# The last expert layer of a fused network, split into two token sets

## The chip, the cores and the metric

One NeuronCore of a Trainium2 chip runs the whole network in one launch. Its engines are TensorE (PE), VectorE (DVE), ScalarE (ACT), GpSimd (POOL) and SyncE (SP); each works through its own instructions in order, and they wait for each other by semaphores. The metric is the device time of one execution in microseconds (us). The kernel before takes 1184.07 us, the median of three runs (1182.13 to 1184.41).

## The reference

Six layers, h of shape 128 x 48 x 128 (6144 tokens of width 128):

```python
h = tokenizer(x); h = concatenate([h, txt])            # 16 + 32 tokens a batch
h = h + selective_scan(layernorm(h))
h = h + top2_experts(layernorm(h))                      # 8 experts of 512
h = h + autocorrelation_attention(layernorm(h))         # this stage and the next are the case
# last layer: 8 experts of 256, each token goes to one
xf = layernorm(h);  logits = xf @ Wg + bg;  idx = argmax(logits)
y  = relu(xf @ W1[e] + b1[e]) @ W2[e] + b2[e]           # for e = idx of the token
out = h + y
```

## The kernel before

`attention` (L1679 on) works through the 6144 tokens in 16 turns of 384 (three tiles of 128 rows). Each turn normalises, projects, takes spectra, finds the best lags, mixes the values, and ends with a small two-layer network. It is software-pipelined: the function `turn(t, ...)` of each engine does the projections and correlation of turn t + 1, the values of turn t (`lag_weights`, `value_spectra`, `decomposed`), the small network and the residual of turn t - 1 (`hidden`, `output`, `result`, `result_turned`, `residual`, `normalised1`, `low_tokens`), and the routing of turn t - 2. Turns 2 to 11 are a hardware loop; the last ones are written out, each with less in it: turn 15 has no projections left, turn 16 has only the small network of 15 and the routing of 14, and turn 17 has only the routing of 15. The order of the calls in `turn` is the order on each engine.

The routing of a turn's tokens goes round several engines. `low_tokens` on DVE (L2278) writes the last part of the token rows; SP transposes them, three DMA transposes a turn (L1795); PE forms the `logits` (L2089 to L2091); DVE's `choose` picks the expert (L2286 to L2296); PE's `ranks` counts the places (L2097); DVE's `places` (L2302 to L2307) makes row numbers; and POOL's `send` scatters the three tiles to a DRAM buffer `rows1` with three indirect DMAs (L1848). In `rows1` each expert has a region. Two details matter: POOL computes the standard deviations of the next layer's norm in `deviation1` (L1840, L1842), behind `send` in its order, and DVE's `normalised1` waits for them.

After turn 17, DVE's `finish` reads the tokens per expert (`s_total`), computes where each expert's rows end (`params.tail`) and, for each of NT1 = 24 + 7 = 31 tiles of 256 rows, its expert and its first row (`s_tabled`, L2325 to L2341). SP then writes eight pads behind the experts' last rows (L1786), waits for these and for all sends, and the block ends with a barrier.

`routed_experts` is a block of its own with 31 tiles. For a tile SP reads its first row from the table (L2475), transposes 256 token rows by DMA into `xE` (L2479) and loads the other half of the rows, residual and token number, into `xr` (L2482). PE's `hidden` (seven matmuls, L2513 to L2519) fills a PSUM bank, ACT takes the Relu (L2503), DVE the low part `hl` (L2550), PE's `output` (two times seven matmuls, L2528 to L2533) fills another, DVE adds the residual into `og` (L2558), and POOL scatters the 256 rows to the output with two indirect DMAs (L2492). PE does `output` of tile i - 2 behind `hidden` of tile i. Three PSUM banks take the hidden values, three the outputs, and eight buffers each `xE`, `xr` and `og`.

The weights of the last layer are loaded at the attention's start, behind a wait for POOL's memsets (L2422, L263); ACT makes their fp16 high parts at the end of turn 13 (L270), and DVE the low parts in turn 17 (L2313). At the attention's start POOL gathers and mixes the rows of the layer before (L1824, L1831 to L1836), three tiles a turn, and DVE waits for them.

## Time and profile before

| | us |
|---|---|
| median of three runs | 1184.07 |
| the profiled execution | 1173.24 |
| its span | 1171.3 |
| attention, first gather to last send | 563.8 to 1055.6 |
| first to last scatter of the last layer | 1081.2 to 1164.2 |
| busy, whole span: PE, DVE, POOL, ACT | 788.6, 734.7, 563.7, 291.0 |

The times in the rows are microseconds from the start of the span of this one execution. An idle time in brackets ends where the row begins, and behind the arrow stands what ended it. Where a row has a count over one it stands for instructions merged. The profiled execution is 10.83 us shorter than the median of the timed runs.

### The profile page before, as it was taken

Reading aid. Unit: us, or ns where it says so; the run is one execution under the profiler, and the core shown is the slowest. Engines: PE = TensorE matmul, PEld = TensorE weight load, DVE = VectorE, ACT = ScalarE, POOL = GpSimd, SP = SyncE. Lnnn points to the kernel's source line nnn. Section 1 sums busy time; section 2 is a strip of 40 time slices with the busy share of each in tenths; the row PEclk is TensorE's granted clock in tenths of the full one; section 3 lists DMA queues with packets and bytes.
Section 4 is the critical chain, followed back from the end, with each engine's and each line's share of the span. In section 5 each row is a group of like instructions: output and inputs, shape, how many; then the busy total and the mean of one; then the engine's idle time right before and its main releaser. Section 6 shows DMA issues by size and latency. Waiting matters only on the chain. (4 is left out here: it accounts for less than half of the span.)

```text
span 1171.3 us, 21596 instructions
## 1 busy us (share of the span) xinstructions
PE 788.6 (67%) x6310; PEld 599.1 (51%) x6310; DVE 734.7 (63%) x2634; ACT 291.0 (25%) x507; POOL 563.7 (48%) x805
## 2 busy tenths in 40 slices
PE   1794701110787799996026989999989999833673
PEld 1784701110676688985012656556665666622563
DVE  3349557417665688886036889889888887551332
ACT  1342453543221132321001222222222223101221
POOL 3232453760587722222688557667763321121765
PEclk8997555555788999998558989999999899655997
DMA  8950060120277333331113011111110000014662
GB/s 213 329 159 1 1 201 9 35 57 0 62 198 202 85 78 83 75 82 47 32 46 90 21 35 44 38 47 34 48 36 20 30 26 21 23 35 128 149 139 56
DMA packets 146075, 88.35 MB, mean 75 GB/s; under 512 B 73657, under 2 KB 136981, under 8 KB 145471
## 3 DMA queue, kind: packets, MB, share of 16 engines
q1 hardware_dynamic: 132232, 63.21, 20.9%
q0 software_dynamic: 10752, 22.80, 6.6%
q10 hardware_dynamic: 2999, 1.19, 0.5%
q8 instruction: 49, 0.80, 0.3%
q14 instruction: 43, 0.35, 0.1%
HBM read 34.09 MB, written 38.64 MB: 62 GB/s over the span
## 5 line engine op out<-in xcount | busy, mean ns | idle before, releaser
L1246 POOL DMA_INDIRECT rows_in<-h,e_place x96 | 96.1, 1002 | 72.5 <-DVE e_place L1563 45.3
L1848 POOL DMA_INDIRECT rows<-a_row,a_place x48 | 48.1, 1001 | 164.1 <-DVE a_place L2307 148.7
L1977 PE MATMUL psum<-a_qkv,cst 96*96 96x512 f32 x224 | 111.5, 605 | 1.6 <-DVE a_qkv L2185 1.6
L1348 ACT ACTIVATE e_hh<-psum 128x1024 f16<-128x1024 f32 x62 | 63.5, 1024 | 189.3 <-PE psum L1416 186.9
L1824 POOL DMA_INDIRECT a_got<-rows_out,h_tok x96 | 96.2, 1002 | 28.2 <-issue 16.2
L1601 DVE SCALAR_TENSOR_TENSOR e_hl<-psum,e_hh 128x1024 f16<-128x1024 f32 x62 | 75.8, 1223 | 42.3 <-ACT e_hh L1348 42.2
L1430 PE MATMUL psum<-m_w2h,e_hh 128*128 x496 | 91.4, 220 | 0.0
L1431 PE MATMUL psum<-m_w2l,e_hh 128*128 x496 | 91.3, 220 | 0.0
L1432 PE MATMUL psum<-m_w2h,e_hl 128*128 x496 | 91.2, 220 | 0.0
L1996 PE MATMUL psum<-a_wqkv,a_xnT 128*96 128x512 f32 x128 | 71.7, 689 | 18.6 <-POOL a_row L1873 11.9
L2492 POOL DMA_INDIRECT out_dram<-x_og,x_xr x62 | 60.2, 972 | 48.4 <-DVE x_og L2558 33.4
L1363 PE MATMUL psum<-e_turn,h 128*128 128x128 f16 x96 | 12.4, 310 | 96.3 <-DVE h L1498 96.3
L1414 PE MATMUL psum<-e_xE,m_w1h 128*128 128x256 f16 x248 | 70.4, 284 | 0.0
L1415 PE MATMUL psum<-e_xE,m_w1h 128*128 128x256 f16 x248 | 70.4, 284 | 0.0
L1416 PE MATMUL psum<-e_xE,m_w1l 128*128 128x256 f16 x248 | 70.2, 283 | 0.0
L1409 PE MATMUL psum<-e_sel,e_b1s 128*128 x124 | 49.5, 399 | 27.2 <-DMA e_xE<-rows_in 17.8
L1255 POOL TENSOR_TENSOR e_ve<-e_mv,e_eps 128x2 f32<-128x2 f32 x62 | 15.8, 254 | 104.3 <-DVE e_mv L1615 104.1
L2550 DVE SCALAR_TENSOR_TENSOR x_hl<-psum,x_hh 128x512 f16<-128x512 f32 x31 | 21.4, 692 | 68.9 <-ACT x_hh L2503 68.9
L1363 PEld LDWEIGHTS psum<-e_turn,h 128*128 128x128 f16 x96 | 9.2, 140 | 98.3 <-DVE h L1498 73.9
L2058 PE MATMUL psum<-cst,a_pz 96*128 96x48 f32 x256 | 51.2, 283 | 0.0
L1635 DVE SCALAR_TENSOR_TENSOR e_og<-e_z,e_rs,e_bet 128x128 f32<-128x128 f32 x124 | 38.3, 350 | 20.6 <-POOL e_rs L1257 20.3
L1977 PEld LDWEIGHTS psum<-a_qkv,cst 96*96 96x96 f32 x224 | 33.0, 165 | 33.1 <-issue 21.4
(400 smaller groups left out, 2522.8 us busy)
## 6 DMA issues: line engine op xcount, KB each, us to landing
rows_in<-nothing SPq DMA_DIRECT2D x1, 7936.0 KB, 35.4
rows_out<-e_og SPq DMA_DIRECT2D x62, 128.0 KB, 1.8
x_xr<-rows SPq DMA_DIRECT2D x31, 132.0 KB, 2.3
img<-in_x_dram SPq DMA_DIRECT2D x2, 1728.0 KB, 8.8
img<-in_x_dram SPq DMA_DIRECT2D x2, 1632.0 KB, 10.1
h_tok<-h_rows SPq DMA_DIRECT2D x1, 3168.0 KB, 15.1
rows<-q_pad SPq DMA_DIRECT2D x9, 260.0 KB, 2.5
h_rows<-h_tok SPq DMA_DIRECT2D x1, 2112.0 KB
```

Of the source, the lines that this page charges most:

```text
L1246: V.indirect_dma_start(rows_in, bass.IndirectOffsetOnAxis(ap=place[:, k, j:j + 1], axis=0), row16[:, j].rearrange("p h d -> p (h d)"), Non ...
L1348: A(hh[i % 3][:].rearrange("p c n -> p (c n)"), psum[:, 1024 + 1024 * (i % 2):2048 + 1024 * (i % 2)], ACT.Relu).then_inc(s_hh, 1)
L1414: pe.matmul(o, w1h[:, bass.ds(e, 1), w], xh, start=False, stop=False)
L1415: pe.matmul(o, w1h[:, bass.ds(e, 1), w], xl, start=False, stop=False)
L1416: mm = pe.matmul(o, w1l[:, bass.ds(e, 1), w], xh, start=False, stop=c > c0)
L1430: pe.matmul(o, xh, w2h[:, bass.ds(e, 1), c, :], start=False, stop=False)
L1431: pe.matmul(o, xh, w2l[:, bass.ds(e, 1), c, :], start=False, stop=False)
L1432: mm = pe.matmul(o, xl, w2h[:, bass.ds(e, 1), c, :], start=False, stop=c == FC - 1)
L1601: V.scalar_tensor_tensor(hl[i % 3][:].rearrange("p c n -> p (c n)"), psum[:, 1024 + 1024 * (i % 2):2048 + 1024 * (i % 2)], 0.0, hh[i % 3][ ...
L1824: nc.gpsimd.indirect_dma_start(got[j % NR][:, k], None, g["rows_out"], bass.IndirectOffsetOnAxis(ap=h_tok[:, j, D + k:D + k + 1].bitcast(I ...
L1977: pe.matmul(bank[b][0:L2, :], con(m), flat(x), start=True, stop=True).then_inc(s, 1)
L1996: pe.matmul(bank[1 + j % 2][0:L2, :], xnT[k][:, j * L2:(j + 1) * L2], flat(wqkv[:]), start=True, stop=True).then_inc(s_qkvb, 1)
```

## The change

The tokens of turns 0 to 12 form a first set, those of turns 13 to 15 a second one, each with its own DRAM buffer, its own table and its own tiles: (4992 + 8 x 255) / 256 = 27 tiles and (1152 + 8 x 255) / 256 = 12 tiles, 39 in all. `routed_experts` is gone; its work is now a series of 41 steps inside the attention block. Step s does `hidden`, Relu and `hl` of tile s and `output`, `og` and the scatter of tile s - 2. On PE, ACT, DVE and POOL, 1, 1, 1, 3 and 6 steps (`X`) stand between the calls of what were turns 15 to 17, which are written out in a new order, and all others behind them.

- The hidden values have two PSUM banks (0 and 1), the outputs one (bank 2); bank 3 takes what the last turns had in 6 and 7.
- The table of the first set is made in turn 14 (count and tail) and at the beginning of turn 15. SP writes the eight pads of the first set behind the transposes of turn 13, waits for them, fetches tiles 0 to 5, transposes turn 14, fetches 6 and 7, transposes turn 15, and fetches the rest, each from tile 8 on behind a wait for `hidden` of eight tiles earlier.
- The second set's buffer is cleared as a whole in turns 0 to 7, by eight DMAs of 1408 rows, instead of padded.
- The `xr` loads move from SP to ACT, ahead of the Relu of their step.
- The weights are loaded first of all in the attention block; their high parts come ahead of the first turn on ACT, their low parts behind `normalised(0, 0)` on DVE.
- POOL fills one more small table (`region_b`, eight memsets) before PE may begin.

```diff
-CAP = 50 * P
+SET_TURNS = (13, 3)
+SET_ROWS = tuple(384 * n for n in SET_TURNS)
 
 NOWHERE = 1 << 20
 TS = 256
 SUB = TS // P
-NT1 = T // TS + E1 - 1
+NT1 = tuple((n + E1 * (TS - 1)) // TS for n in SET_ROWS)
+CAPS = tuple(n + TS for n in SET_ROWS)
...
+            rows1 = [nc.dram_tensor(f"rows1{c}", (E1 * CAPS[c] + TS, RW), F32).ap() for c in range(2)]
             params = RoutedParams(nc, a, held)
             attention(nc, a, locals(), weights, attention_params, params)
-            routed_experts(nc, a, locals(), weights, params)
...
-            turn(AG - 1, 1, AG // 2 - 1, newest=False, new=False, mid=False)
-            turn(AG, 0, AG // 2, newest=False, new=False, mid=False, old=False)
-            turn(AG + 1, 1, AG // 2, newest=False, new=False, mid=False, old=False, last=False)
...
+        X = (1, 1, 1, 3, 6)
...
+                weights.load(sp)
                 params.load(sp)
-                weights.load(sp)
...
+                def clear(e):
+                    n = CAPS[1] // P
+                    sp.dma_start(rows1[1][e * CAPS[1]:(e + 1) * CAPS[1]].rearrange("(s p) w -> p s w", p=P),
+                                 params.pad[:, 0:1].broadcast_to([P, n, RW])).then_inc(s_cleared, 16)
...
+                def fetch(i):
+                    c, n = tiles[i]
+                    k = i % NX
+                    if n == 0:
+                        sp.wait_ge(s_tabled, c + 1)
+                        for q in range(2):
+                            sp.wait_ge(s_sent[q], 16 * NT * len(range(q, SET_TURNS[0] if c == 0 else AG, 2)))
+                    base = sp.value_load(params.base[c][0:1, n:n + 1], min_val=0, max_val=E * CAPS[c])
+                    if i >= NX:
+                        sp.wait_ge(s_h, i - NX + 1)
+                    sp.dma_start_transpose(xE[k][:], rows1[c][bass.ds(base, TS)][:, 0:D].bitcast(F16)).then_inc(s_x[k], 16)
+
+                for c in range(2):
+                    fill(rows1[c][E * CAPS[c]:], s_cleared)
+                for t in range(AG - 2):
+                    tokens_turned(t)
+                    if t < E:
+                        clear(t)
+                    if t == SET_TURNS[0]:
+                        sp.wait_ge(s_tail, 1)
+                        for e in range(E):
+                            start = sp.value_load(params.tail[0:1, e:e + 1], min_val=0, max_val=E * CAPS[0])
+                            fill(rows1[0][bass.ds(start, TS)], s_filled)
+                sp.wait_ge(s_filled, 16 * E)
+                for i in range(6):
+                    fetch(i)
+                tokens_turned(AG - 2)
+                for i in range(6, NX):
+                    fetch(i)
+                tokens_turned(AG - 1)
+                for i in range(NX, NTS):
+                    fetch(i)
...
+                def step(s):
+                    if s >= 2:
+                        i = s - 2
+                        k = i % NX
+                        pool.wait_ge(s_og, i + 1)
+                        for q in range(SUB):
+                            nc.gpsimd.indirect_dma_start(
+                                out, bass.IndirectOffsetOnAxis(
+                                    ap=xr[k][:, q, AT_TOKEN - D:AT_TOKEN - D + 1].bitcast(I32), axis=0),
+                                og[k][:, q], None, bounds_check=T - 1, oob_is_err=False).then_inc(s_out[k], 16)
...
+                freed(AG - 1)
+                steps(X[0])
+                send(AG - 3)
+                steps(X[1])
+                deviation1(AG - 2)
+                steps(X[2])
+                freed(AG)
+                steps(X[3])
+                send(AG - 2)
+                deviation1(AG - 1)
+                steps(X[4])
+                send(AG - 1)
+                steps.all()
...
+                def rest(i):
+                    if i < NTS:
+                        c, n = tiles[i]
+                        k = i % NX
+                        if n == 0:
+                            act.wait_ge(s_tabled, c + 1)
+                            for q in range(2):
+                                act.wait_ge(s_sent[q], 16 * NT * len(range(q, SET_TURNS[0] if c == 0 else AG, 2)))
+                            if c == 0:
+                                act.wait_ge(s_filled, 16 * E)
+                        base = act.value_load(params.base[c][0:1, n:n + 1], min_val=0, max_val=E * CAPS[c])
+                        if i >= NX:
+                            act.wait_ge(s_out[k], 16 * SUB * (i // NX))
+                        act.dma_start(xr[k][:], rows1[c][bass.ds(base, TS)][:, D:RW].rearrange("(s p) w -> p s w", p=P)
+                                      ).then_inc(s_r[k], 16)
+
+                def step(s):
+                    rest(s)
+                    if s < NTS:
+                        act.wait_ge(s_h, s + 1)
+                        if s >= 3:
+                            act.wait_ge(s_xy, s - 2)
+                        A(hh[s % 3][:].rearrange("p c n -> p (c n)"), bank[s % 2][:], ACT.Relu).then_inc(s_hh, 1)
+
+                steps = Steps(step)
...
-                    if new and not newest:
-                        weights.high_parts(act, s_weights)
-
+
+                weights.high_parts(act, s_weights)
                 tokens(0, 0)
                 turns(act, turn)
+                t = AG - 1
+                hidden(t - 1)
+                steps(X[0])
+                lag_weights(t, 1)
+                weight_spectrum(t, 0)
+                weight_spectrum(t, 1)
+                result(t - 1, 3)
+                steps(X[1])
+                decomposed(t)
+                high_tokens(t - 1, 0)
+                steps(X[2])
+                hidden(t)
+                steps(X[3])
+                result(t, 3)
+                high_tokens(t, 1)
+                steps(X[4])
+                steps.all()
...
+                def tile_output(i, e):
+                    if i == 0:
+                        after(pe, s_corrc, AG)
+                    pe.wait_ge(s_hl, i + 1)
+                    if i >= 1:
+                        pe.wait_ge(s_og, i)
...
+                def step(s):
+                    if s < NTS:
+                        if tiles[s][1] == 0:
+                            pe.wait_ge(s_tabled, tiles[s][0] + 1)
+                        owners[s] = owner_of(s)
+                        tile_hidden(s, owners[s])
+                    if s >= 2:
+                        tile_output(s - 2, owners[s - 2])
...
+                t, two = AG - 1, AG // 2 - 1
+                hidden(t - 1)
+                logits(t - 2, 1, two)
+                steps(X[0])
+                lag_weights(t, 1)
+                ranks(t - 2, True)
+                output(t - 1)
+                value_spectra(t, 1, 0, 1)
+                result(t - 1, 3)
+                value_spectra(t, 1, 1)
+                result_turned(t - 1, 3)
+                steps(X[1])
+                decomposed(t, 1)
+                steps(X[2])
+                hidden(t)
+                logits(t - 1, 0, two + 1)
+                output(t)
+                steps(X[3])
+                ranks(t - 1, True)
+                result(t, 3)
+                result_turned(t, 3)
+                steps(X[4])
+                logits(t, 1, two + 1)
+                ranks(t, True)
+                after(pe, s_done, AG)
+                total()
+                steps.all()
...
+                def tile_step(s):
+                    if s < NTS:
+                        dve.wait_ge(s_hh, s + 1)
+                        V.scalar_tensor_tensor(hl[s % 3][:].rearrange("p c n -> p (c n)"), bank[s % 2][:], 0.0,
+                                               hh[s % 3][:].rearrange("p c n -> p (c n)"), ALU.max, ALU.subtract
+                                               ).then_inc(s_hl, 1)
+                    if s >= 2:
+                        i = s - 2
+                        q = i % NX
+                        dve.wait_ge(s_xy, i + 1)
+                        dve.wait_ge(s_r[q], 16 * (i // NX + 1))
+                        V.scalar_tensor_tensor(og[q][:], bank[2][:, 0:TS].rearrange("p (s d) -> p s d", s=SUB),
+                                               1.0 / YW, xr[q][:, :, 0:D], ALU.mult, ALU.add).then_inc(s_og, 1)
...
+                low_parts()
...
+                tabled(0)
+                lag_weights(t, 1)
+                choose(t - 2, fresh=True)
+                steps(X[0])
+                places(t - 2, 1)
+                output_bias(t - 1)
+                value_spectra(t, 0)
+                value_spectra(t, 1)
+                residual(t - 1, 0, 3)
+                steps(X[1])
+                normalised1(t - 1, 0)
+                low_tokens(t - 1, 0)
+                steps(X[2])
+                choose(t - 1)
+                output_bias(t)
+                steps(X[3])
+                places(t - 1, 0)
+                residual(t, 1, 3)
+                normalised1(t, 1)
+                low_tokens(t, 1)
+                steps(X[4])
+                choose(t)
+                places(t, 1)
+                counted(1)
+                tabled(1)
+                steps.all()
```

## Rows read from the trace of the kernel before

**Rows 1.** The page, part 4: the chain that ended last, share of the span by engine.

```profile
SPq 6%; issue 1%; POOL 0%; DMA 0%; POOLq 0%; PE 0%; DVE 0%; ACT 0%; DVEq 0%
```

**Rows 2.** The chain in order of time (start, us, what): one tile on SP's queue.

```profile
1076.28 1.21 SPq L2479
1077.68 0.43 SPq L2482
1078.16 0.28 SPq L2475
...
1078.85 1.22 SPq L2479
```

**Rows 3.** Timeline of POOL (start, us, line, operation, count, [idle before <- releaser]).

```profile
1036.15 1.04 POOL L1848 DMA_INDIRECT rows<-a_row,a_place  x1 [20.40 <-DVE a_place L2307]
...
1081.18 0.97 POOL L2492 DMA_INDIRECT out_dram<-x_og,x_xr  x1 [25.61 <-DVE x_og L2558]
...
1163.25 0.97 POOL L2492 DMA_INDIRECT out_dram<-x_og,x_xr  x1 [0.30 <-issue]
```

**Rows 4.** Stretches: PE, PEld, DVE, ACT, POOL busy, granted clock, DMA share, GB/s.

```profile
1000.00:1026.00 26.00, 21.80 (x97) 14.87 (x97) 11.85 (x51) 4.28 (x8) 4.09 (x5) 0.63 0.08 22
1026.00:1050.00 24.00, 7.79 (x52) 6.13 (x51) 11.31 (x34) 2.09 (x4) 4.09 (x5) 0.57 0.11 28
...
1100.00:1130.00 30.00, 20.66 (x232) 17.34 (x233) 11.67 (x24) 6.57 (x11) 22.11 (x24) 1.00 0.62 141
```

**Rows 5.** Timeline of ACT, then of PE: high parts of the weights and what follows.

```profile
975.00 1.90 ACT L270 ACTIVATE m_w2h<-m_w 128x2048 f16<-128x2048 f32 x1
...
977.43 0.52 PE L2071 MATMUL psum<-a_w,a_r 128*96 128x128 f32 x2 [2.45 <-ACT a_r L1932]
```

**Rows 6.** Timeline of DVE: before the low parts' new place, two SBUF inputs, a low part.

```profile
592.40 1.70 DVE L2176 TENSOR_SCALAR a_xn<-h_tok,a_mv,a_rs 128x128 f32<-128x128 f32 x3 [2.46 <-POOL a_rs L1818]
...
636.49 0.55 DVE L2234 SCALAR_TENSOR_TENSOR a_c<-a_c,a_ew 128x384 f32<-128x384 f32 x1
...
1042.90 2.29 DVE L2313 SCALAR_TENSOR_TENSOR m_w1l<-m_w,m_w1h 128x2048 f16<-128x2048 f32 x1
```

**Rows 7.** Timeline of POOL: mixing of gathered rows, and eight small memsets.

```profile
596.62 0.63 POOL L1831 TENSOR_TENSOR a_got<-a_got,h_tok 128x256 f32<-128x256 f32 x1
...
606.50 0.32 POOL L1871 MEMSET a_region<- 128x3 f16 x8
...
636.39 1.10 POOL L1831 TENSOR_TENSOR a_got<-a_got,h_tok 128x256 f32<-128x256 f32 x1
```

**Rows 8.** Timeline of SP's queue: a turn's transposes, the fills, the first tile.

```profile
996.00 3.75 SPq L1795 DMA_TRANSPOSE a_xT<-a_row  x3
...
1052.45 9.19 SPq L1786 DMA_DIRECT2D rows<-q_pad  x8
1068.52 1.27 SPq L2479 DMA_TRANSPOSE x_xE<-rows  x1
```

**Rows 9.** Timeline of PE in the last turns and at the first tile.

```profile
1002.90 0.74 PE L2071 MATMUL psum<-a_w,a_r 128*96 128x128 f32 x2 [0.45 <-ACT a_r L1932]
...
1048.03 0.17 PE L2089 MATMUL psum<-q_rth,a_xT 128*128 128x8 f16 x1 [12.20 <-DMA a_xT<-a_row]
...
1071.29 0.61 PE L2513 MATMUL psum<-q_sel,q_b1s 128*128 x1 [20.76 <-DMA x_xE<-rows]
```

**Rows 10.** Timeline of ACT: the decomposed rows of turn 15.

```profile
1026.41 0.49 ACT L1924 ACTIVATE a_xs<-psum 128x384 f32<-128x384 f32 x1 [5.33 <-PE psum L2058]
```

**Rows 11.** Timeline of DVE: logits of 14; tokens of 15 split; last places; last table.

```profile
1028.98 0.18 DVE L2286 TENSOR_TENSOR a_lg<-psum,q_bg 128x24 f32<-128x24 f32 x1 [6.18 <-PE psum L2091]
...
1042.43 0.56 DVE L2278 SCALAR_TENSOR_TENSOR a_row<-a_xf,a_row 128x384 f16<-128x384 f32 x1 [0.59 <-ACT a_row L1941]
...
1050.98 0.17 DVE L2307 CAST a_place<-a_kb 128x3 int32<-128x3 f32 x1
...
1054.52 0.17 DVE L2341 TENSOR_SCALAR q_base<-a_first 1x31 int32<-1x31 f32 x1
```

More of the change, by code:

```diff
@@ L2123, in turn @@
                     if late:
-                        ranks(t - 2)
+                        ranks(t - 2, second)
+                    if mid and not new:
+                        total()
                     if mid:
@@ L2356, in turn @@
                         places(t - 2, k)
+                    if mid and not new:
+                        counted(0)
                     if old:
```

306 lines of the change are left out of this document (137 added, 169 removed).

## The prediction

> **What bounds the kernel now.** I read the page, then the chain of waits that ended last, then timelines of the engines over the last turns, with the busy time of stretches beside them. The chain names SP's queue, and almost nothing else, for the end of the span [rows 1]. In order of time it shows why: one tile of the last layer costs SP a transpose (1.21 us), the load of the rest of the rows and the reading of the table, 2.57 us from transpose to transpose, of which the load holds 0.48 us (1077.68 to 1078.16) [rows 2]. The chain hides how near the next bound is. POOL scatters a tile with two indirect DMAs of 0.97 us, 0.30 us apart, which is 1.27 us each and 2.55 us a tile. 62 of them run from 1081.18 to 1164.22; from the first start to the last are 82.07 us against 61 x 1.27 = 77.5, so POOL stands only 4.6 us in between [rows 3]. PE, DVE and ACT need far less: in the 30 us from 1100, with 11 to 12 tiles, PE is busy 20.66 us, DVE 11.67, ACT 6.57 [rows 4]. So the last layer runs at POOL's pace whoever serves the tiles, and it begins late: the last places stand at 1051.15 [rows 11], the first result leaves at 1081.18 [rows 3]. Before that, from 1026 to 1050, PE is busy for 7.79 of 24 us [rows 4], and 12.20 us of it are one wait for the transposed tokens of turn 15 [rows 9].
>
> **The change, part by part.** Times are those of the profiled execution.
>
> *Start of the attention.* The low parts, two DVE operations of 2.29 us, leave turn 17, where DVE is waiting anyway (gain 0), and stand behind `normalised(0, 0)`, from 594.1 to 598.7 [rows 6]. POOL mixes from 596.62 [rows 7], and everything early hangs on POOL. At 636.39 a mixing operation takes 1.10 instead of 0.63 us, while DVE runs one with two SBUF inputs for 0.55 us from 636.49 [rows 6, 7]. The low part has two SBUF inputs too, and overlaps the mixing for 2.1 us (596.62 to 598.7). The ends are 0 and 4.6 (both low parts whole); I take 1.8, as the rows show a delay of 0.47 for an overlap of 0.55. The eight more memsets cost 0.3 (0.32 for eight) [rows 7], and PE waits for them. Sum: +2.1. The high parts on ACT (2 x 1.90 us) now lie before the first tokens, when ACT is idle. The eight clears move 1.46 MB each (1408 rows of 1040 bytes), 10 us at the 141 GB/s of [rows 4]. What hides them is that the queue's next transposes come a turn later and POOL's gathers run two turns ahead of their use. I take 0; were a turn to wait for its clear, it would cost it up to those 10 us.
>
> *Turn 14.* Without the high parts ahead of it, PE's wait of 2.45 us for `a_r` shrinks to the 0.45 of the next turn [rows 5, 9]: -2.0. The count and the tail on DVE add two operations of about 0.3 us (13 take 3.7 us, 1050.98 to 1054.69 [rows 11]), half of it on the path: +0.3. From here all is 1.7 us earlier.
>
> *When can tile 0 start?* The transposes of turn 13 start at 996.00 - 1.7 = 994.3 and take 3.75, the eight fills behind them 9.19 [rows 8]: 1007.3. About 1.7 for the last to land (a tile transpose lands 1.5 us after its issue of 1.27: 1068.52, 1071.29 [rows 8, 9]), 0.69 from table read to transpose [rows 2], 2.77 to landing: 1012.5. PE, in order, has nothing but this step ahead of `lag_weights(15)` from the time at which it would start `output(14)`, 1002.90 - 0.45 - 1.7 = 1000.8 [rows 9]. It stands for 11.7 us, and ACT, DVE and POOL with it. This is the largest new wait: queued behind it are `ranks(13)`, `output(14)` and all values of turn 15.
>
> *Step 0 to the split of turn 14.* Before, from 1002.90 to the copy of the decomposed rows at 1026.41 [rows 9, 10] are 23.5 us. PE idles 4.2 us of 26 there, at a mean granted clock of 0.63, so mostly at 1.2 GHz [rows 4]. The new order puts `ranks` and `output` into those gaps (-3.5), more of it falls behind the rise of the clock (-2), and two `hidden` come in, 1.9 us at 1.2 GHz and 0.95 at 2.4 GHz (half of 20.66 / 11): +3. That makes 21.0, 1033.5. ACT and DVE split the tokens of turn 14 only then, about 2 us (0.49, 0.52 and 0.56 with their waits): 1035.5. From split to logits are 5.04 us before (1042.99 to 1048.03) [rows 9, 11]; steps 1 and 2 fit beside it. `choose(14)` begins at 1041.1 instead of 1028.98 [rows 11]: 12.1 late.
>
> *Steps 3 to 5.* From `choose(14)` to POOL's send of turn 14 were 7.2 us (1028.98 to 1036.15). Three steps stand between; PE needs 1.9 to 3.8 us a step, and with one output bank each step also waits for the `og` of the one before. I take 2.3: +6.8. On POOL the scatters of tiles 1 to 3 (7.7 us) end at about the same time. Send at 1055.1, and the tokens of turn 15 are split 6.84 us later (1036.15 to 1042.99): 1061.9 against 1042.99 before.
>
> *Steps 6 to 11.* SP fetches tile 8 only behind the transposes of turn 15: 1061.9 + 3.75 + 0.69 + 2.77 = 1069.1, and a tile each 2.57 - 0.48 = 2.09 us: tile 11 at 1075.4. Then `hidden` and `output`, 1.9: logits of 15 at 1077.6, places 3.1 later (1048.03 to 1051.15), the table 3.55 later: 1084.3; `hl` and `og` of tile 10: 1085.5. POOL meanwhile: tiles 4 and 5 to 1068.9, a pause until `og` of 6 at 1072.3, tiles 6 to 9 (10.2) to 1082.7, the send of turn 15 (3 x 1.27, with its start 4.1): 1086.8.
>
> *The rest.* 29 of 39 tiles are left for POOL: 29 x 2.55 = 74.0, so the last scatter ends at 1160.8, 3.4 us before 1164.22. The barrier, the pads behind the last send and the start of a new block (1051.15 to 1081.18) are gone, but four fifths of what they free go into eight more tiles (8 x 2.55 = 20.4). The pauses of 4.6 I set to 0, since SP now needs 2.09 a tile and fetches ahead; kept, they cost up to 4.3. Behind the last scatter the 7.1 us stay.
>
> Sum: -3.4 + 2.1 = -1.3 on a span of 1171.3, 1170.0. The profiled execution took 1173.24, 1.94 more than its span and 10.83 less than the median of the runs; moved to that, 1182.8. A difference under 0.2% (2.4 us) can't be told from none.
>
> **Rivals.** *POOL is fed without a break* (faster). POOL's idle time is what is lost, and 3.7 us of it lie before tile 6; if the clock is high beside the turns and the `og` of 6 to 10 come at once, POOL goes on from `og` of 4 at 1063.3: 6 x 2.55 + 4 + 74.0 ends at 1156.6, with the start -5.5: 1178.6. If the clock and the reordering save another 3 us before the split of turn 15: 1175.6. For it: PE has room [rows 4]. Against: tile 8 stands behind the transposes.
>
> *The steps inside the turns cost their cold price* (slower). PE falls to 1.2 GHz in each of the long waits, as it does now (0.57 from 1026 to 1050 [rows 4]). A step then takes 3.8 instead of 2.3, and PE, DVE and ACT serve the tile ahead of the turn's own work, which sets the end. Nine steps (3 to 11) at +1.5 are 13.5, of which the waits for tiles 8 to 11 hide 3: +10.5, 1193.3. It decides from about 0.4 us more a step (nine give 3.6).
>
> *The low parts hold POOL for their whole 4.6, and POOL's pauses stay* (slower a little): +2.8 and +2, 1187.6. For it: the 1.10 row; against: of the 4.6 us, POOL spends the first half issuing, not mixing.
>
> *It does not do what it says*: with tile 0 landing at 1012.5, PE waits where it should work, and steps 6 to 11 end behind the gap of 12.20 that they were to fill. That is in the sum; were tile 0 later still, by as much as the 9.19 of the fills, it is the slower case again.
>
> **How the numbers follow.** Forecast as summed 0.42 (own range 1179 to 1187); POOL fed throughout 0.28 (1173 to 1179); cold steps or a later tile 0, 0.22 (1187 to 1200); lock and pauses 0.08. Range 1172 to 1193, which leaves out the far part of the slow case and some of the fast one. Faster by over 0.2%: all of the second and a third of the first, 0.42. Within: half of the first and a little of the others, 0.23. Slower: 0.35.
>
> **What would show it.** Right: PE idle for about 12 us before its first matmul of tile 0, released by a DMA; the last `send` on POOL near 1087; then 58 scatters 1.27 us apart; mixing at 596 to 599 late by 2 us; a span near 1170. Wrong: tile 0 present before PE asks for it; steps inside the turns over 3 us each; pauses between the last scatters; a chain that ends on ACT or PE instead of POOL.

## The result and the profile after

The kernel after takes 1187.86 us, the median of 16 runs (1182.58 to 1199.18), beside 1181.17 for the kernel before on the same chip (1171.84 to 1185.75): a ratio of 1.0083, 95% interval 1.0049 to 1.0116. It is slower: the medians lie 6.7 us apart, and the ratio stands for 9.8 us (5.8 to 13.7). Now and then an execution falls into a slower state of the chip; medians here and below count all, ratios and intervals leave those out. The time lies inside the predicted range (1172 to 1193), but the forecast was 1.3 us less, too little to be told from no change, and the move goes the other way by more than the measurement is uncertain.

The profiled execution took 1187.84 us, its span 1186.1 against the 1170.0 that the sum gave. Part 4 of the page after, the chain's share of the span by engine, no longer has SP's queue at its head [rows 1]:

```profile
PE 22%; DVE 9%; POOL 6%; issue 6%; DMA 3%; SPq 3%; ACT 1%; DVEq 0%; POOLq 0%; ACTq 0%
```

The timeline of the kernel after (start, us, engine, line, operation, count, idle time before and who ended it) gives the stations of the prediction one by one:

```profile
567.21 1.04 POOL L1885 DMA_INDIRECT a_got<-rows_out,h_tok  x1 [0.48 <-POOL a_bqkv L1872]
...
597.46 2.28 DVE L2540 SCALAR_TENSOR_TENSOR m_w1l<-m_w,m_w1h 128x2048 f16<-128x2048 f32 x1
...
597.74 2.92 POOL L1885 DMA_INDIRECT a_got<-rows_out,h_tok  x1 [0.28 <-POOL h_tok L1897]
...
599.67 2.28 DVE L2540 SCALAR_TENSOR_TENSOR m_w2l<-m_w,m_w2h 128x2048 f16<-128x2048 f32 x1
...
600.97 1.80 POOL L1885 DMA_INDIRECT a_got<-rows_out,h_tok  x1 [0.30 <-issue]
602.79 0.63 POOL L1892 TENSOR_TENSOR a_got<-a_got,h_tok 128x256 f32<-128x256 f32 x1
...
613.36 3.73 PE L2132 MATMUL psum<-a_wqkv,a_xnT 128*96 128x512 f32 x4 [14.84 <-POOL a_row L1953]
...
1003.00 3.75 SPq L1828 DMA_TRANSPOSE a_xT<-a_row  x3
1008.07 8.83 SPq L1815 DMA_DIRECT2D rows<-q_pad  x8
1020.02 11.27 SPq L1840 DMA_TRANSPOSE a_x_E<-rows  x6
...
1023.68 0.61 PE L2265 MATMUL psum<-q_sel,q_b1s 128*128 x1 [15.06 <-DMA a_x_E<-rows]
...
1064.16 0.98 POOL L1910 DMA_INDIRECT rows<-a_row,a_place  x1 [0.30 <-issue]
...
1070.36 0.56 DVE L2501 SCALAR_TENSOR_TENSOR a_row<-a_xf,a_row 128x384 f16<-128x384 f32 x1 [0.59 <-ACT a_row L2035]
...
1078.26 0.61 PE L2265 MATMUL psum<-q_sel,q_b1s 128*128 x1 [3.71 <-DMA a_x_E<-rows]
1093.05 0.97 POOL L1910 DMA_INDIRECT rows<-a_row,a_place  x1 [0.31 <-issue]
...
1096.89 0.97 POOL L1920 DMA_INDIRECT out_dram<-a_x_og,a_x_r  x1 [0.30 <-issue]
...
1169.67 0.97 POOL L1920 DMA_INDIRECT out_dram<-a_x_og,a_x_r  x1 [0.30 <-issue]
```

The mechanism is there: PE stands for tile 0 (15.06 us), the steps run between the last turns, and from 1096.89 POOL issues 58 scatters without a pause, 73.75 us to the end of the last at 1170.64. What the sum has no term for comes behind it. The span ends at 1186.1, so 15.5 us stand behind the last scatter; before they are 7.1 (1164.22 to 1171.3 [rows 3]). The waits on SP's queue (who waited <- for whom: us in total, times, longest), then the instructions at the block's own line (count, duration in ns, first to last start), both of the kernel after:

```profile
SPq L1808 <- PEq L1808: 8.0, 1, 8.0
SPq L196 <- PEq L196: 4.6, 12, 0.7
```

```profile
L1808 POOLq DRAIN  x1: 20392/20392/20392, 1159.5 to 1159.5; - x1
...
L1808 SPq DRAIN  x1: 7/7/7, 1172.1 to 1172.1; - x1
```

And the same two views of the kernel before:

```profile
SPq L2470 <- PEq L2470: 3.8, 1, 3.8
SPq L194 <- PEq L194: 1.5, 4, 0.4
```

```profile
L2470 POOLq DRAIN  x1: 10939/10939/10939, 1158.4 to 1158.4; - x1
...
L2470 SPq DRAIN  x1: 13/13/13, 1165.7 to 1165.7; - x1
```

Read them so. SP has waited for every output at 1172.1 (before 1165.7), 1.5 us behind the last scatter's end in both kernels. POOL is still in the drain that ends its block, until 1179.9 (before 1169.3), and everyone waits: 8.0 us against 3.8. Then the semaphores of the stage are cleared, one group of names at a time, each with a barrier of all engines: 12 rounds of 0.50 us, 6.0 us from 1180.1 to 1186.1. The kernel before has four at the end (1.8 us); its other eight stand where attention ends, between the two blocks. The change took the second block away and moved these rounds, it did not remove them.

Against the sum, term by term, in this trace (+ is later than predicted): 3.4 us ahead of the change's first instruction (the first gather starts at 567.21, at 563.77 before); start of attention +3.0 (from the first gather to the row split of turn 0, DVE's `low_tokens`, 5.1 us more than before, 2.1 predicted); turn 14 +0.1 (from the split of turn 0 to that of turn 13, 1.6 us less than before); tile 0 on PE, 20.7 us behind the transposes of turn 13 instead of 18.2, +2.5; from tile 0 to the split of turn 14, 19.7 instead of 23.0, -3.3; from there to the split of turn 15, 27.6 instead of 26.4, +1.2; to the last scatter +0.8; behind it +8.4. That is 16.1 = 1186.1 - 1170.0.

### The profile page after: what moved, and what is told of

Read it like the earlier page. It is cut to its first block, busy times and chain, and to the rows that moved or that the text cites. A ratio compares the mean times of both kernels' runs of the same rounds, so it can differ in the third digit from the quotient of the medians.

```text
span 1186.1 us, 22335 instructions
## 1 busy us (share of the span) xinstructions
PE 807.2 (68%) x6479; PEld 612.6 (52%) x6479; DVE 744.5 (63%) x2662; ACT 295.9 (25%) x515; POOL 582.7 (49%) x829
## 4 chain that ended last, share of the span: by engine, by line
PE 22%; DVE 9%; POOL 6%; issue 6%; DMA 3%; SPq 3%; ACT 1%; DVEq 0%; POOLq 0%; ACTq 0%
PE psum L2113 5%; PE psum L2132 3%; POOL a_got L1885 3%; SPq L1828 2%; DMA a_xT<-a_row 2%; POOL out_dram L1920 1%; PE psum L2207 1%; PE psum L2208 1%; PE psum L2218 1%; PE psum L2194 1%; PE psum L2193 1%; PE psum L2162 1%; PE psum L2265 1%; DVE a_pz L2426 1%; DVE a_xn L2399 1%
## 5 line engine op out<-in xcount | busy, mean ns | idle before, releaser
L1885 POOL DMA_INDIRECT a_got<-rows_out,h_tok x96 | 98.9, 1030 | 28.2 <-issue 16.1
L1602 DVE SCALAR_TENSOR_TENSOR e_hl<-psum,e_hh 128x1024 f16<-128x1024 f32 x62 | 75.8, 1223 | 43.6 <-ACT e_hh L1349 43.5
L1920 POOL DMA_INDIRECT out_dram<-a_x_og,a_x_r x78 | 76.0, 974 | 46.5 <-DVE a_x_og L2588 27.6
L1431 PE MATMUL psum<-m_w2h,e_hh 128*128 x496 | 91.6, 221 | 0.0
L1432 PE MATMUL psum<-m_w2l,e_hh 128*128 x496 | 91.6, 221 | 0.0
L1433 PE MATMUL psum<-m_w2h,e_hl 128*128 x496 | 91.6, 221 | 0.0
L1410 PE MATMUL psum<-e_sel,e_b1s 128*128 x124 | 49.5, 399 | 28.3 <-DMA e_xE<-rows_in 18.9
L1256 POOL TENSOR_TENSOR e_ve<-e_mv,e_eps 128x2 f32<-128x2 f32 x62 | 15.7, 253 | 106.3 <-DVE e_mv L1616 106.0
L2580 DVE SCALAR_TENSOR_TENSOR a_x_hl<-psum,a_x_hh 128x512 f16<-128x512 f32 x39 | 26.9, 690 | 58.1 <-ACT a_x_hh L2059 53.5
```

The lines of the kernel that those rows point to most:

```text
L1431: pe.matmul(o, xh, w2h[:, bass.ds(e, 1), c, :], start=False, stop=False)
L1432: pe.matmul(o, xh, w2l[:, bass.ds(e, 1), c, :], start=False, stop=False)
L1433: mm = pe.matmul(o, xl, w2h[:, bass.ds(e, 1), c, :], start=False, stop=c == FC - 1)
L1602: V.scalar_tensor_tensor(hl[i % 3][:].rearrange("p c n -> p (c n)"), psum[:, 1024 + 1024 * (i % 2):2048 + 1024 * (i % 2)], 0.0, hh[i % 3][ ...
L1885: nc.gpsimd.indirect_dma_start(got[j % NR][:, k], None, g["rows_out"], bass.IndirectOffsetOnAxis(ap=h_tok[:, j, D + k:D + k + 1].bitcast(I ...
L1920: nc.gpsimd.indirect_dma_start(out, bass.IndirectOffsetOnAxis(ap=xr[k][:, q, AT_TOKEN - D:AT_TOKEN - D + 1].bitcast(I32), axis=0), og[k][: ...
```

## The experiments

Each effect below is read from the traces, between stations, as well as from the times: single executions of one kernel lie up to 20 us apart here, and an interval is about 0.4% to either side. Every ratio is to the kernel before on the same chip; the kernel after had 1.0083, and 1.0068 when it was timed again on another chip.

**The low parts late.** Everything else of the change stays; on DVE the two operations go behind the turns.

```diff
                 normalised(0, 0)
-                low_parts()
...
                 t = AG - 1
+                low_parts()
                 tabled(0)
```

> The kernel after, with the two low-part operations of the weights back behind the turns: they stand on VectorE just ahead of the first set's table, as late as they can. The high parts and the load stay early. Theory (the two operations hold POOL's gather issues beside them at 2.92 and 1.80 us instead of 1.04 and 0.95, and this late start leaves TensorE at the low clock for the four transforms of turn 1, 3.73 instead of 1.96): the issues are back at 1.0, the transposes of turn 0 come 4.9 us (2.7 + 2.2) earlier than in the kernel after against the first expert stage's end, and the last send with them, less up to 4.6 us that the two operations now hold the table and lag weights of turn 15; since SP's eight fills end only at 1016.5 the table has 4 us to spare, so I expect 1183 to 1186 beside 1187.9, -3 us. Rival (the mixing or the memsets cost the time): the start does not move by more than 1 us and the time grows by up to 2.

Measured: 1179.71 us, ratio to before 1.0025 (0.9987 to 1.0064). Its timeline at the start:

```profile
565.61 1.04 POOL L1885 DMA_INDIRECT a_got<-rows_out,h_tok  x1 [0.48 <-POOL a_bqkv L1872]
...
596.17 1.04 POOL L1885 DMA_INDIRECT a_got<-rows_out,h_tok  x1 [0.28 <-POOL h_tok L1897]
597.52 0.95 POOL L1885 DMA_INDIRECT a_got<-rows_out,h_tok  x1 [0.31 <-issue]
...
609.06 3.47 PE L2132 MATMUL psum<-a_wqkv,a_xnT 128*96 128x512 f32 x4 [12.11 <-POOL a_row L1953]
638.73 3.73 PE L2113 MATMUL psum<-a_qkv,cst 96*96 96x512 f32 x4 [0.78 <-DVE a_qkv L2408]
```

The two issues at the same place behind the first gather (30.5 to 30.6 us in both kernels) are back at 1.04 and 0.95 us, and PE's first projections stand 43.45 us behind the first gather; 46.15 in the kernel after. So the low parts cost 2.7 us at the start, and what is left over the 43.18 of before, 0.27, is about what the eight memsets take (0.32). The second half of the theory falls: the four transforms of turn 1 are at 3.73 us here too, with the low parts gone. Their place at DVE's last turn costs nothing visible: turn 13's split to turn 14's takes 40.2 us, 40.4 in the kernel after. By the ratio the gain is some 0.5%, with intervals that overlap; of it the trace explains the 2.7 us.

**The low parts early, alone.** The kernel before with this one part:

```diff
-                params.load(sp)
                 weights.load(sp)
+                params.load(sp)
...
+                weights.high_parts(act, s_weights)
                 tokens(0, 0)
...
                 normalised(0, 0)
+                low_parts()
```

> The kernel before with one part of the change alone: the load of the last stage's weights ahead of the parameters' load, the high parts ahead of ScalarE's first tokens, the low parts on VectorE behind the first normalisation. Two sets, steps and fills stay as before. Theory: the start of attention is 2.7 to 4.9 us later (gather issues held beside the two low-part operations, then the cold transforms of turn 1), turn 14 is 1.6 to 2.0 us shorter, together +1 to +3 us against the kernel before. Rival (the start of attention costs nothing, POOL's gathers having slack): -2 us.

Measured: 1179.66 us, ratio 1.0008 (0.9969 to 1.0047), which can't be told from none. The timeline of this kernel shows the cost in the same place:

```profile
566.31 1.04 POOL L1824 DMA_INDIRECT a_got<-rows_out,h_tok  x1 [0.48 <-POOL a_bqkv L1811]
...
596.86 2.92 POOL L1824 DMA_INDIRECT a_got<-rows_out,h_tok  x1 [0.28 <-POOL h_tok L1836]
600.08 1.81 POOL L1824 DMA_INDIRECT a_got<-rows_out,h_tok  x1 [0.30 <-issue]
...
612.23 3.41 PE L1995 MATMUL psum<-a_wqkv,a_xnT 128*96 128x512 f32 x4 [14.60 <-POOL a_row L1873]
```

45.92 us from gather to projections, 2.7 more than before: the effect is of this part alone and repeats in every kernel that has it (45.9 to 46.2 in eight traces; 43.2 to 43.5 in the five without). The gain of turn 14 can't be shown: with the high parts in turn 13, the splits of turns 12 and 13 lie 26.8, 26.1 and 26.1 us apart in three traces, here 26.5, in the traces with the whole change 23.4 to 27.7.

**Scatter of one kernel.** Both kernels again, unchanged.

> The kernel after once more, unchanged, beside the other kernels of this call and the kernel before on one chip, to tell its own scatter from the effects of the edits. Theory: its trace repeats the tail (15.5 us behind the last scatter), the 58 scatters of 73.8 us and the stretch of 40.3 us from the row split of turn 13 to that of turn 14; what differs by 2 to 10 us between executions is the way to turn 12, where TensorE's granted clock changes at other places. Rival: the tail too differs by several us between executions of one kernel.

> The kernel before once more, for a second trace of it. Theory: the start of attention repeats (first projections 43.2 us behind the first gather) and the tail (7.1 us); where the four transforms of turn 1 are at the high clock or at the low one (1.96 or 3.73 us), and the lengths of turns 1, 2, 9 to 13, differ from the first trace by what the clock grants, not by the kernel. Rival: the clock is granted as in the first trace, and the 2.2 us that the kernel after loses there are its own.

Measured: after again 1184.79 us, ratio 1.0068 (1.0031 to 1.0105), profiled span 1181.4; before again 1178.03, ratio 1.0010 to the shared runs of before, profiled span 1178.9. From the timeline of before, again:

```profile
565.30 1.04 POOL L1824 DMA_INDIRECT a_got<-rows_out,h_tok  x1 [0.48 <-POOL a_bqkv L1811]
...
608.51 3.55 PE L1996 MATMUL psum<-a_wqkv,a_xnT 128*96 128x512 f32 x4 [11.88 <-POOL a_row L1873]
...
638.19 3.73 PE L1977 MATMUL psum<-a_qkv,cst 96*96 96x512 f32 x4 [0.78 <-DVE a_qkv L2185]
```

The start repeats (43.21) and so does the tail (7.1); the transforms of turn 1 are at 3.73 us, 1.96 in the first trace of the same kernel. From the first gather to the split of turn 12 the two traces of before take 404.9 and 412.1 us, the two of after 408.8 and 408.3. So the first trace of before, on which the sum stood, was one in which the clock rose early. From the gather to the first projections the change costs 3.0 us, 0.9 more than forecast; the other 2.1 of the 3.0 us "start" above come behind the projections, where the two traces of before differ by 2.0 us as well, and belong to the clock and not to the change. The 3.4 us ahead of it are scatter as well: the first gather starts at 562.8 to 567.2 over all traces, with no order in it by kernel.

**One clear, one barrier a stage.**

```diff
-        def clear():
-            nc.clear_and_free_semaphores(made)
-            nc.all_engine_barrier()
-
-        ctx.callback(clear)
+        held = groups.get(id(ctx))
+        if held is None:
+            held = groups[id(ctx)] = []
+
+            def clear():
+                nc.clear_and_free_semaphores(held)
+                nc.all_engine_barrier()
+                del groups[id(ctx)]
+
+            ctx.callback(clear)
+        held.extend(made)
         return made
```

> The kernel after, with one clear of semaphores and one barrier for each ExitStack instead of one for each group of names. Theory (8.4 us more behind the last scatter are half the 12 rounds of clears that now all stand at the end, 0.50 us each, and half a longer drain of POOL): the tail from the last scatter's end to the span's end falls from 15.5 to about 10 (11 rounds fewer by 0.5 us), time -5 us, and the rounds of the first expert stage and of the front, earlier in the kernel, give some us more where they stand between stages: 1180 to 1183. Rival (the rounds are hidden, or the barriers only wait for the drain, which then gets longer): the tail stays at 14 to 15.5 and the time within 1 us of the kernel after.

Measured: 1179.93 us, ratio 1.0013 (0.9973 to 1.0053). The last scatter on its timeline and the waits on SP's queue:

```profile
1159.88 0.97 POOL L1927 DMA_INDIRECT out_dram<-a_x_og,a_x_r  x1 [0.30 <-issue]
```

```profile
SPq L1815 <- PEq L1815: 8.0, 1, 8.0
SPq L201 <- PEq L201: 1.1, 1, 1.1
```

The last scatter ends at 1160.85, the span at 1171.5: 10.65 us behind it instead of 15.5, of which the drain still holds 8.0. So the rounds are on the path and independent of the drain; 4.8 us go with eleven of them. The single round that is left takes 1.1 us.

**The same in the kernel before.** The same edit, in `semaphores` of the kernel before.

> The kernel before with one clear and one barrier for each stage's semaphores. Behind its last scatter stood 4 rounds of clears, 8 more stood between attention and the last stage, 7 in the earlier stages. Theory (each round costs 0.5 us where it stands on the path): the 7.1 us behind the last scatter become 5.6 to 5.9, the stretch between the last send's end and the first tile on TensorE (15.7 us) loses some 3, in all 3 to 6 us less than the kernel before: so the change did not remove the 8 rounds, it moved them. Rival (between the stages the rounds are hidden behind the loads of the next one): only 1.3 us less.

Measured: 1169.65 us, ratio 0.9926 (0.9892 to 0.9961). Its timeline:

```profile
1056.15 0.97 POOL L1855 DMA_INDIRECT rows<-a_row,a_place  x1 [0.30 <-issue]
1070.07 0.60 PE L2520 MATMUL psum<-q_sel,q_b1s 128*128 x1 [17.99 <-DMA x_xE<-rows]
...
1163.23 0.97 POOL L2499 DMA_INDIRECT out_dram<-x_og,x_xr  x1 [0.30 <-issue]
```

From the last send's end (1057.12) to tile 0 are 12.95 us, 15.7 in both traces of before: so seven of the eight rounds between the stages cost 2.7. Behind the last scatter (1164.20) stand 6.0, 1.1 less. Together 3.8, as expected; the times say 5 to 13 us with their interval, of which the traces explain no more than this and perhaps the seven rounds of the earlier stages. What it means for the change: the rounds that it moved had a price where they stood, and that gain was in the prediction, which counted all between the blocks as gone; the 4.2 us that they cost at the end were not.

**The drain.** One drain of POOL by hand, in its idle stretch behind the last gathers, and in another kernel, the second hunk, directly ahead of the last send.

```diff
+                nc.gpsimd.drain()
                 freed(AG - 1)
                 steps(X[0])
...
                 steps(X[4])
+                nc.gpsimd.drain()
                 send(AG - 1)
```

> The kernel after with one drain of POOL put where POOL idles, behind the last gathers and ahead of its wait for the send of turn 13 (about 998 to 1028). Theory A (POOL's drain at a block's end grows with the indirect DMAs that it issued since its last drain: 222 in the kernel after, 8.0 us behind the last landing, 62 in the kernel before, 3.8): 87 are left, the tail falls from 15.5 to about 11, time -4. Theory B (it grows with scatters back to back: 58 without a pause before the block's end): the tail stays at 15.5 and the time too. The drain in the middle itself should take 1 to 5 us of idle time and delay nothing.

> The kernel after with a drain of POOL directly ahead of the last send, so that the drain at the block's end has only 3 sends and 58 scatters behind it. With a drain at 994 the wait for POOL behind the last landing was 5.9 us (87 indirect DMAs since that drain: sends and scatters), without it 8.0 (222: gathers, sends and scatters), in the kernel before 3.8 (62: scatters). Theory A (it steps with the number of indirect DMAs since the last drain, and 61 are as few as the 62 of the kernel before): 3.8 here. Theory C (it goes by the kinds of them, some 2.1 us each for gathers, sends and scatters; here sends and scatters are left): 5.9. The drain itself holds POOL for some us where it is never idle again, so the time is no gain by either: 0 to +3 us against the kernel after.

Measured: idle 1184.76 us, ratio 1.0058 (1.0026 to 1.0091); mid 1185.24, ratio 1.0084 (1.0050 to 1.0118). The waits on SP's queue, and the instruction at the drain's own line, of the kernel with the idle one:

```profile
SPq L1808 <- PEq L1808: 5.9, 1, 5.9
```

```profile
L1973 POOLq DRAIN  x1: 4029/4029/4029, 994.0 to 994.0; - x1
```

and of the kernel with the other its waits, the drain at its own line, and that of the first expert stage (L1145), whose last indirect DMA was issued at 402.2:

```profile
SPq L1808 <- PEq L1808: 3.8, 1, 3.8
```

```profile
L1984 POOLq DRAIN  x1: 7771/7771/7771, 1087.4 to 1087.4; - x1
```

```profile
L1145 POOLq DRAIN  x1: 8660/8660/8660, 547.1 to 547.1; - x1
```

The tails are 13.3 and 11.2 us instead of 15.5, so the 4.2 us that the end drain has grown by belong to what POOL issued before the last send: half goes with a drain at 994, all of it with one ahead of that send. Theory B is out for the growth: 58 scatters back to back end all three kernels. Theory C is out too, since sends and scatters were left in both. Theory A fits the ends of the four kernels: 61 and 62 indirect DMAs since the last drain give 3.8, 87 give 5.9, 222 give 8.0. But the time since the last drain orders them the same way (80 and 106, 170, 613 us), and other drains of these traces fit neither. At the end of the kernel before's attention, 144 of them behind one drain, POOL's drain ends 3.8 to 4.6 us behind the last send's end, less than the 5.1 behind the last scatter of 62 there; the last of the 144 came three at a time, 16 to 26 us apart. The drain ahead of the last send came after 161 of them and ended 5.2 us behind the last scatter, where 87 gave 7.2 at the end. And in the first expert stage, with 96, none issued for 145 us, the drain ended 7.9 us behind POOL's last instruction. What sets the length of a drain stays open.

As a remedy the drains brought nothing that the times show: 1184.76 us with the idle one beside 1184.79 without it, where 4 us less were expected. Ahead of the last send POOL's pause was 6.04 us where it had been 0.30, which eats the 4.2 gained.

**The fills first.**

```diff
                 for t in range(AG - 2):
-                    tokens_turned(t)
-                    if t < E:
-                        clear(t)
                     if t == SET_TURNS[0]:
                         sp.wait_ge(s_tail, 1)
                         ...
+                    tokens_turned(t)
+                    if t < E:
+                        clear(t)
```

> The kernel after, with SP's wait for the tails and its eight fills ahead of the transposes of turn 13 instead of behind them. The tails are written at 991.2 in the trace after, the transposes issue at 1003.0, and eight fills take 8.8 us. Theory (tile 0 comes at 1023.7, 2.5 us later than forecast, because the fills stand in a row behind those transposes, and TensorE stands for it 15 us): the fills end at about 1001, the fetch of tile 0 waits for the table alone (1012.3), TensorE starts tile 0 at about 1016 to 1017, 7 us earlier, and of these 3 to 7 reach the last send: time -3 to -7 us. Rival (what bounds turns 14 and 15 behind step 0 is VectorE's row chain and POOL's sends, which don't wait for tile 0): step 0 comes earlier and the last send moves by less than 1.5 us.

Measured: 1176.97 us, ratio 0.9984 (0.9950 to 1.0018). Its timeline, SP's queue and PE's first step:

```profile
990.95 9.11 SPq L1815 DMA_DIRECT2D rows<-q_pad  x8
1001.57 3.80 SPq L1828 DMA_TRANSPOSE a_xT<-a_row  x3
1011.62 10.60 SPq L1840 DMA_TRANSPOSE a_x_E<-rows  x6
...
1014.78 0.61 PE L2265 MATMUL psum<-q_sel,q_b1s 128*128 x1 [6.89 <-DMA a_x_E<-rows]
```

Tile 0 stands 13.2 us behind the transposes instead of 20.7, PE waits 6.89 us for it instead of 15.06, and all of it reaches the end: from the split of turn 13 to the last send's end are 84.6 us, 94.2 and 91.6 in the two traces of after, 7.0 to 9.6 more. The rival falls. This is the largest loss inside the turns, and it was in the prediction as a wait, but as the price of the change and not as an error of order: the tails stood on DVE at 991.2, 12 us before the transposes that the fills queued behind.

**The fetches of tiles 8 to 11 ahead of turn 15's transposes.**

```diff
                 tokens_turned(AG - 2)
-                for i in range(6, NX):
+                for i in range(6, NX + 4):
                     fetch(i)
                 tokens_turned(AG - 1)
-                for i in range(NX, NTS):
+                for i in range(NX + 4, NTS):
```

> The kernel after with the fetches of tiles 8 to 11 ahead of the transposes of turn 15 on SP's queue. In the kernel after the fetch of tile 8 stands behind those transposes (1070.9 to 1075.4), TensorE starts tile 8 at 1078.3, and POOL, whose scatters of tile 6 wait for that step, pauses from 1078.3 to 1082.8 ahead of eight scatters back to back and the last send. Theory: the last send moves 3 to 4.5 us earlier. Rival (the last send waits for VectorE's places, not for the scatters before it): it moves by less than 1 us.

Measured: 1182.82 us, ratio 1.0030 (0.9998 to 1.0062), beside 1184.79 and 1.0068 for the kernel after on the same chip. Its timeline of POOL:

```profile
1076.88 0.97 POOL L1920 DMA_INDIRECT out_dram<-a_x_og,a_x_r  x1 [0.30 <-issue]
1078.55 0.97 POOL L1920 DMA_INDIRECT out_dram<-a_x_og,a_x_r  x1 [0.69 <-issue]
...
1088.78 1.03 POOL L1910 DMA_INDIRECT rows<-a_row,a_place  x1 [0.30 <-issue]
```

The pause of 4.52 us ahead of eight scatters is 0.69, and the last send comes 18.9 us behind the split of turn 15 instead of 22.7: 3.8 us, as expected. From the send of turn 14 to the last one are 25.1 us, 28.9 and 29.2 in the two traces of after. But the steps before are slower here. POOL waits 9.49 us ahead of the scatters of tile 1, and the splits of turns 14 and 15 lie 29.0 us apart; in the next kernel, which has the early fetches too, these are 8.69 and 28.1, in the seven traces of after and its variants without them 5.3 to 8.0 and 25.0 to 27.6. So the fetches seem to cost part of what they bring, by a way that no run shows. From the split of turn 13 to the last send's end are 91.7 us, no less than the 91.6 of after again, and the intervals of the two ratios overlap: what of the 3.8 us reaches the end is open.

**All of it.** Fills first, one clear a stage, low parts on DVE in turn 13, tiles 8 to 11 early, the drain in POOL's idle stretch.

> The kernel after with five edits: the eight fills ahead of turn 13's transposes (tile 0 came 7 us earlier by it), one clear and one barrier for each stage's semaphores (tail 4.8 us shorter), the low parts on VectorE in turn 13 (POOL gathers nothing then; the start was about 3 us earlier with them late), the fetches of tiles 8 to 11 ahead of the transposes of turn 15 on SP's queue instead of behind them (tile 8 at TensorE some 5 us earlier, and POOL's pause of 4.5 us ahead of its scatters at 1082.8 shorter), and the drain of POOL in its idle stretch. Theory: -9.5 for the last send by the fills, -4.8, -3, -3, and -4 or 0 for the drain against the kernel after in the same call: 20 us less, and 5 to 12 us less than the kernel before. Rival (POOL's scatters and sends become the bound from tile 0 on, so that fills and fetches gain one time only): 12 us less than the kernel after, level with the kernel before.

Measured: 1170.22 us, ratio 0.9934 (0.9902 to 0.9966), beside 1184.79 and 1.0068 for the kernel after on the same chip: 14.6 us less than after (20 were expected, 12 by the rival), and 8 less than before. It beats both kernels. In its trace the tail is 8.5 us, and from the split of turn 13 to the last send's end are 83.4 us, 1.2 less than with the fills alone: the early fetches, of which 3 were expected, add little to the fills. But one clear a stage in the kernel before alone gives 0.9926, measured on another chip. The two can't be told apart, so nothing here shows that two token sets gain anything over one once that cost is gone from both.

## Why the prediction was wrong

The step that failed is "Behind the last scatter the 7.1 us stay". They became 15.5, +8.4, in the first trace and in the second of the kernel after (15.5). It was never worked out: the 7.1 us were carried over as a constant of the kernel, and the chain that I read ends at the last scatter. The rows were to be had: four rounds of 0.5 us and a wait of 3.8 at the end of the trace before, eight rounds more behind the first block. Half of the 8.4 is these rounds, moved from between the blocks (shown by the kernels with one clear: 4.8 us at the end of after, 2.7 between the blocks of before). The other half is POOL's drain, 8.0 instead of 3.8, which now stands behind attention's 144 indirect DMAs as well: with a drain by hand ahead of the last send it is 3.8 again. That the growth comes from what POOL issued before that send is shown by the two drains; by what rule it grows is not.

With this term put right the sum gives -1.3 + 8.4 = +7.1; the start (+0.9) and the stretches up to the last scatter (+2.5 - 3.3 + 1.2 + 0.8) make it +9.2, and by the second trace of the kernel after (+2.1 - 3.3 - 1.3 + 1.2) +6.7; 1.0083 of 1181 us is +9.8 (5.8 to 13.7). The other steps:

- *Start of the attention*, predicted +2.1, measured +3.0 (46.15 - 43.18). The cause was half right. I let the low parts delay the mixing by 1.8 and left the gather issues alone; it was the other way round. The issues beside them took 2.92 and 1.80 us instead of 1.04 and 0.95, and the mixing behind them 0.63 as ever.
- *The clears*, set to 0: nothing in the traces speaks against it. They land 6.4 us after their issue, and from the split of turn 0 to that of turn 8, the turns with a clear, are 198.1 us in the kernel after and 198.0 in the first trace of before.
- *Turn 14*, predicted -1.7, read as -1.6 from one pair of traces. With more traces this is within what the clock moves; neither shown nor refuted.
- *When can tile 0 start*, 12 us of waiting predicted, 15.06 seen: 2.5 us later than the sum has it. The fills began 5.1 us behind the start of the transposes (3.75 in the sum), took 8.83 (9.19), the fetch of tile 0 came 3.1 us behind them (1.7 + 0.7), and it landed on PE in 3.7 (2.8). The wait itself was in the sum (11.7 us), so it is not the step that failed; but what the order of the fills cost of it, 7.0 to 9.6 us, is as much as the tail, and the kernel with the fills first (0.9984) stands no worse against before than the one with the short tail (1.0013).
- *Step 0 to the split of turn 14*, 19.7 us instead of 23.0; *steps 3 to 5*, 27.6 instead of 26.4 (25.1 in the second trace of after). The first is 3.3 shorter in both traces, so what was added there was priced too high in sum; which of its terms isn't shown.
- *Steps 6 to 11* and *the rest* up to the last scatter: right. Tile 8 was predicted on the path behind the transposes of turn 15 and is; the send of turn 14 comes directly behind the scatters of tiles 1 to 3; 58 scatters predicted at 74.0 us took 73.75.

Of the rivals, the cold steps (1193.3) gave the sign but not the mechanism: from tile 0 to the last send's end the two traces take 72.9 and 70.7 us, less than the 74.3 forecast, not more. "POOL is fed without a break" needed tile 8 early, and in the kernel that fetches it early POOL's pause ahead of the last send is gone, 3.8 us there, of which it isn't shown how much reaches the end. "The low parts hold POOL for their whole 4.6, and POOL's pauses stay" came out at 1187.6, the measured time to 0.3 us. That is luck: it is 3.5 us above the 1184.07 of before, where 6.7 to 9.8 were measured against the 1181.17 beside it, and its reason holds for a small part only. The lock costs 0.9 more than the forecast, and the pauses behind the last send are gone. That tile 0 comes later still was named too, as a slower case, and gave 2.5.

## What to carry to other kernels

Work out what stands behind the last useful instruction as a term of its own: which drains, which barriers, how many semaphore clears, and which of them a merged stage brings to the end of the kernel, where nothing hides them. When a stage is split so that its second half may start early, walk each queue once more and ask of every instruction ahead of the new first fetch whether it must be there: the fills, whose input was ready 12 us before the transposes that they queued behind, cost 7.0 to 9.6 us, more than the 3.4 that the change was to bring. And take the price of a change from stations within a trace that repeat to 0.1 us, not from the difference of two spans of which one may have had the better clock; then look whether what is gained between two stations is still there at the last one.

## What the runs showed of the hardware

- The drain of POOL at the kernel's end outlasted the last landing by 3.8 us with 61 or 62 indirect DMAs since the drain before it, 5.9 with 87, 8.0 with 222; in an idle stretch, 135 issued and the last send over, it took 4.03 us by itself. Other drains (96, 144, 161) don't fit that order, and what sets the length is open.
- The issue of a gather beside a DVE operation with two SBUF inputs took 2.92 us instead of 1.04, the next 1.80 instead of 0.95; each ended 0.8 to 0.9 us behind the operation that ran when it began.
- A clear of semaphores with its barrier of all engines took 0.50 us at the end of the kernel; joining them saved 0.44 us for each of eleven there and 0.39 for each of seven between two blocks.
- The granted clock of TensorE changes at other places in each execution of one kernel. The three turns from the row split of turn 0 to that of turn 3 took 29.2, 23.8 and 24.0 us (before) or 27.6, 26.3 and 25.2 (before, again), the four transforms of turn 1 took 1.96 or 3.73 us, and the way to the split of turn 12 differed by 7.2 us.
